# Starting the FFN before its last weight tiles are quantized, with a new quantizer and the tile stores in the load queue

**Profile.** The page is one execution under the profiler, slowest core; times in us unless marked ns, Lnnn a source line. Parts: engine busy times, 40 slices in busy tenths (PEclk is TensorE's granted clock), DMA queues, the critical chain, the costliest instruction groups (busy, mean ns, idle before and its releaser), DMA issues.

```text
span 1758.4 us, 22881 instructions; the slowest of 8 cores (1739.4 to 1758.4 us)
## 1 busy us (share of the span) xinstructions
PE 1270.7 (72%) x7494; PEld 426.4 (24%) x7494; DVE 844.4 (48%) x1137; ACT 841.1 (48%) x1022; POOL 311.7 (18%) x350
## 2 busy tenths in 40 slices
PE   2551544356418988789788977899889789998966
PEld 0120211011102222222222222222222234443422
DVE  2255736677873442563323372334233348754532
ACT  0662474487305665457566754687668601210100
POOL 1000000154120233020410212202220320101011
PEclk8775867555658989899899988999899989999988
DMA  9988797897642234343422326232623266765746
GB/s 256 303 232 225 248 287 218 251 308 239 231 166 74 84 99 130 113 132 92 101 92 97 102 93 178 90 91 73 156 84 108 66 182 210 182 177 157 203 142 169
DMA packets 146514, 283.07 MB, mean 161 GB/s; under 512 B 91744, under 2 KB 92000, under 8 KB 133088
## 3 DMA queue, kind: packets, MB, share of 16 engines
q1 hardware_dynamic: 137904, 260.12, 49.5%
q0 software_dynamic: 1584, 8.91, 3.1%
q10 hardware_dynamic: 6912, 12.59, 1.9%
HBM read 235.96 MB, written 33.55 MB: 153 GB/s over the span
## 4 chain that ended last, share of the span: by engine, by line
PE 45%; DVE 18%; issue 12%; DMA 12%; ACT 8%; POOL 3%; SPq 1%; DVEq 1%; ACTq 0%; POOLq 0%
PE ps_w L824 16%; PE ps_w L947 6%; DMA scr_w<-R 5%; ACT PT L695 4%; PE ps_sc L683 4%; PE ps_den L640 3%; PE ps_sc L824 3%; DVE S L633 2%; PE ps_sc L947 2%; DVE R L370 2%; PE ps_pv L651 2%; DMA R<-R 2%; DVE R L367 2%; DVE st L548 2%; DMA R<-wq 2%
## 5 line engine op out<-in xcount | busy, mean ns | idle before, releaser
L695 ACT ACTIVATE PT<-ps_sc,negM 128x1024 bf16<-128x1024 f32 (+3 forms) x640 | 592.0, 984 | 336.5 <-PE ps_sc L683 262.9
L824 PE MATMUL ps_w<-R,S 128*128 128x512 fp8e4 x1472 | 396.5, 398 | 67.2 <-DMA S<-scr_xq 31.7
L683 PE MATMUL ps_sc<-qn,khat 32*128 32x512 bf16 (+3 forms) x1280 | 176.5, 382 | 90.1 <-ACT PT L695 85.5
L947 PE MATMUL ps_w<-R 128*128 128x512 fp8e4 x640 | 176.5, 407 | 41.2 <-DMA R<-R 34.0
L824 PEld LDWEIGHTS ps_w<-R,S 128*128 128x128 bf16 x1472 | 121.9, 100 | 272.1 <-issue 177.0
L703 POOL TENSOR_TENSOR PT<-PT,tri 128x512 bf16<-128x512 bf16 x64 | 78.3, 1224 | 458.1 <-ACT PT L695 457.6
L843 DVE SCALAR_TENSOR_TENSOR R<-R,ps_w 128x512 f32<-128x512 f32 x92 | 63.1, 686 | 192.5 <-ACT R L837 192.5
L640 PE MATMUL ps_den<-PT,ones 128*32 128x512 bf16 (+3 forms) x1280 | 127.5, 388 | 29.5 <-POOL PT L708 16.3
L837 ACT ACTIVATE R<-ps_w,xsT 128x512 f32<-128x512 f32 x92 | 63.2, 687 | 158.2 <-PE ps_w L824 95.0
L370 DVE SCALAR_TENSOR_TENSOR R<-R,wthr 128x2048 fp8e4<-128x2048 f32 x48 | 113.2, 2358 | 51.9 <-DMA scr_w<-R 45.7
L708 POOL TENSOR_SCALAR PT<-PT,hflag_sb 128x512 bf16<-128x512 bf16 x64 | 108.4, 1694 | 110.4 <-ACT PT L695 110.3
(11 more groups left out here) (160 smaller groups left out, 1282.0 us busy)
## 6 DMA issues: line engine op xcount, KB each, us to landing
R<-scr_w SPq DMA_DIRECT2D x192, 512.0 KB, 4.3
R<-wffn SPq DMA_DIRECT2D x90, 1024.0 KB, 8.4
scr_w<-R ACTq DMA_DIRECT2D x48, 256.0 KB, 5.4
S<-xt POOLq DMA_DIRECT2D x7, 1024.0 KB, 14.9
R<-scr_x SPq DMA_DIRECT2D x12, 512.0 KB, 6.0
y<-R SPq DMA_DIRECT2D x12, 512.0 KB, 7.3
R<-wq SPq DMA_DIRECT2D x4, 1024.0 KB, 26.8
S<-xo SPq DMA_DIRECT2D x8, 512.0 KB, 3.7
```

The costliest lines, as they stand in the source:

```text
L683: t = pe(lambda e, j=j, gi=gi, tc=tc, kc=kc, stc=stc: e.matmul(ps_sc[:, j * 512 + stc:j * 512 + 512], khat[32 * j:32 * j + 32, kc:kc + 128 ...
L695: t = act(lambda e, hf=hf, pp=pp, stc=stc: e.activation(PTr[pp][:, 2 * hf:2 * hf + 2, stc:512], PSr[:, 2 * hf:2 * hf + 2, stc:512], AF.Exp ...
L824: t = pe(lambda e, c=c, b=b, kw=kk[w], i=i: e.matmul(wring.bufs[b], xqT[u % 2][:, i * 1024 + c * 128:i * 1024 + c * 128 + 128], wbuf[kw][: ...
L947: t = pe(lambda e, c=c, ic=ic, b=b, kw=kw, i=i: e.matmul(wring.bufs[b], hs.hqT[i][:, ic * 128:ic * 128 + 128], wbuf[kw][:, c * 512:(c + 1) ...
```

**Old kernel.**

- time, median of 3 runs (lowest to highest): 1756.94 us (1754.73 to 1763.59)
- profiled execution: its time, its span on the slowest core: 1760.0 us, 1758.4 us
- busy: TensorE, VectorE, ScalarE: 1270.7, 844.4, 841.1 us
- the chain that ended last, by engine: TensorE, VectorE, issue, DMA: 45%, 18%, 12%, 12%
- attention's matmuls (scores, sums, values) over all 320 steps, TensorE busy: 176.5 + 127.5 + 125.0 us
- a 1 MB weight tile, issue to landing, median: 8.4 us
- a quantized tile's store, issue to landing, median: 5.4 us

**Reference program.**

```python
def _weight_quant(w):                        # w_gate, w_up, w_down: 4096 x 1024 each
    scale = 1.0 / jnp.clip(jnp.mean(jnp.abs(w)), 1e-05)
    return jnp.clip(jnp.round(w * scale), -1.0, 1.0) / scale
def _act_quant(x):
    scale = 127.0 / jnp.clip(jnp.max(jnp.abs(x), axis=-1, keepdims=True), 1e-05)
    return jnp.clip(jnp.round(x * scale), -128.0, 127.0) / scale
def _bitlinear(x, w):
    return jnp.einsum('bsi,oi->bso', _act_quant(x), _weight_quant(w))
...
x = _layernorm(x + attention(x))             # 16 heads, 4096 rows, scores over 32 columns
gate = _silu(_bitlinear(x, w_gate)); up = _bitlinear(x, w_up)
x = _layernorm(x + _bitlinear(gate * up, w_down))
```

**Patch.** FFN is created when 89 of the 102 items are issued; the last 13, which quantize the third matrix's (w_down's) tiles, are issued between FFN's steps, and at the latest when a w_down tile is to be loaded. Each load of a quantized tile waits only for its own matrix's stores. Three tiles instead of two are kept per matrix (so 13 are read again), and the ring has 7 buffers instead of 6, plus one for the last tiles. The projections take 44 items instead of 60; attention takes 0.65 a step instead of 2 in 3 and later 1. The quantizer is now a multiplication by the reciprocal scale with a lower clamp into int8, and an upper clamp into fp8. Stores are issued by the sync engine, which also issues the loads.

```diff
-        NF, KEEP = 6, 2
-        fw = [rv(2048 * k, 2048) for k in range(NF)]
-        fq4 = [rv((12288, 12800, 16896)[k], 512) for k in range(3)]
+        NF, KEEP = 7, 3
+        fw = [rv(2048 * k, 2048) for k in range(NF)] + [rv(14336, 2048)]
+        qb = sb("qb", [128, 2048], F32)
+        fq4 = [qb[:, 512 * k:512 * k + 512] for k in range(3)]
         fq = [q.bitcast(FP8) for q in fq4]
-        fb = rv(13312, 1024).bitcast(BF16)
+        fi = qb[:, 1536:2048].bitcast(I8)
...
+        n_main = order.index(("quant", 2, 0))
+        n_mainl = loads.index(("quant", 2, 0))
+        n_sums = order.index(("sum", 2, 15))
...
         def stream_prefetch():
-            while st["load"] < len(loads) and slots:
-                k = slots.pop(0)
+            while st["load"] < len(loads):
+                main = st["load"] < n_mainl
+                free = slots if main else slots2
+                if not free or not (main or st["proj"] and st["item"] > n_sums):
+                    return
+                k = free.pop(0)
                 it = loads[st["load"]]
-                t_ld[it] = dma("sync", fw[k], src_of(it), qF[k], [s_free[k]])
+                t_ld[it] = dma("sync", fw[k], src_of(it), qF[k],
+                               [s_free[k]] + ([] if main else t_proj + [st["junk"]]))
...
                 t = dve(lambda e, k=k, a=a: e.tensor_scalar(
-                    fb, fw[k], wthr[:, 2 * a + 1:2 * a + 2], None, ALU.is_lt),
-                    [t_ld[key], st["scl"], st["fb"]])
-                t = st["fb"] = dve(lambda e, k=k, o=o, a=a: e.scalar_tensor_tensor(
-                    fq[o], fw[k], wthr[:, 2 * a:2 * a + 1], fb,
-                    ALU.is_gt, ALU.subtract, saturate=False), [t, t_fq[o]])
-
-                def out(a=a, b=b, o=o, t=t):
-                    t_fq[o] = dma("scalar", sW[8 * a + b // 2, :,
-                                               (b % 2) * 512:(b % 2) * 512 + 512],
-                                  fq4[o], qFo[o], [t])
-                    t_wready[a].append(t_fq[o])
-
-                stream_out(1)
-                outs.append(out)
+                    fi, fw[k], wscl[:, a:a + 1], -1.0, ALU.mult, ALU.max),
+                    [t_ld[key], st["scl"], st["fi"]])
+                t2 = st["fi"] = dve(lambda e, o=o: e.tensor_scalar(
+                    fq[o], fi, 1.0, None, ALU.min, saturate=False), [t, t_fq[o]])
             if kind != "sum" or b < 16 - KEEP:
                 s_free[k] = t
-                slots.append(k)
+                if k < NF and st["load"] < n_mainl:
+                    slots.append(k)
+                elif k in (4, NF):
+                    slots2.append(k)
             stream_prefetch()
+            if kind in ("keep", "quant"):
+                t_fq[o] = dma("sync", sW[8 * a + b // 2, :, (b % 2) * 512:(b % 2) * 512 + 512],
+                              fq4[o], qFo[o], [t2])
+                t_wready[a].append(t_fq[o])
...
-                stream_step()
-                if n % 4 == 1:
+                if n % 5 != 4:
                     stream_step()
...
-                t_wl[n] = dma("sync", wbuf4[k], sW[wlist[n]], qWf[k], w_free[k])
+                while wlist[n] >= 16 and st["item"] < len(order):
+                    stream_step()
+                t_wl[n] = dma("sync", wbuf4[k], sW[wlist[n]], qWf[k],
+                              w_free[k] + t_wready[wlist[n] // 8])
...
         def ffn():
             u = 0
-            t_f0.extend(t_wready[0] + t_wready[1] + t_wready[2])
-            t_f0.extend([(cV, cV.v), (cG, cG.v)])
+            t_f0.extend([(cV, cV.v), (cG, cG.v), (cA, cA.v)])
...
-            load_w(NW)
             while u < 8 and not att_over[0]:
                 while not try_prologue(u):
                     yield None
+                load_w(NW)
                 t_am = yield from up(u, setA)
...
         for part in attention():
-            n_part += 1
-            if st["item"] < len(order):
-                if n_part % 3 != 0 or n_part > 32:
-                    stream_step()
-                if st["item"] >= len(order):
-                    stream_out(0)
-            elif ffn_it[0] is None:
+            items += 0.2 if ffn_on[0] else 0.65
+            while items >= 1.0:
+                items -= 1.0
+                stream_step()
+            if st["item"] >= n_main and ffn_it[0] is None:
                 ffn_it[0] = ffn()
                 ffn_on[0] = True
```

More of the change, by code:

```diff
@@ L10 @@
 FP8 = mybir.dt.float8e4
+I8 = mybir.dt.int8
 AF = mybir.ActivationFunctionType
@@ L156, in build_nc @@
         ones32 = sb("ones32", [128, 32], BF16)
-        onesf = sb("onesf", [128, 128], F32)
         mhalf = sb("mhalf", [128, 1], F32)
@@ L160, in build_nc @@
         gcol = sb("gcol_sb", [128, 2], F32)
-        grow = sb("grow_sb", [128, 64], F32)
         hflag = sb("hflag_sb", [128, 1], F32)
@@ L167, in build_nc @@
         swb = sb("swb", [128, 3], F32)
-        wthr = sb("wthr", [128, 6], F32)
+        wscl = sb("wscl", [128, 3], F32)
         swgu = sb("swgu", [128, 1], F32)
@@ L207, in build_nc @@
         wv = rv(16640, 256).bitcast(BF16)
+        onesf = rv(16896, 128)
+        grow = rv(17024, 64)
         wq = S[:, 0:4096].bitcast(BF16)
@@ L234, in build_nc @@
         dma("sync", gcol[:], dgc, qS)
-        dma("sync", grow[:], dgr, qS)
+        dma("sync", grow, dgr, qS)
         t_small = dma("sync", hflag[:], dhf, qS)
@@ L242, in build_nc @@
         t_eps = pool(lambda e: e.memset(epsc[:], 1e-6))
-        pool(lambda e: e.memset(onesf[:], 1.0))
+        pool(lambda e: e.memset(onesf, 1.0))
         pool(lambda e: e.memset(ones32[:], 1.0))
@@ L266, in build_nc @@
             negM[:], negM[:], -1.01 * 0.125 * 8.0 * float(np.sqrt(32.0))), [t])
-        qF = [sem(f"qF{k}") for k in range(NF)]
+        qF = [sem(f"qF{k}") for k in range(NF + 1)]
         qFo = [sem(f"qFo{k}") for k in range(3)]
@@ L281, in build_nc @@
         for c5 in range(8):
-            n = (10, 5)[c5 % 2]
+            n = (7, 3)[c5 % 2]
             order += fill[:n]
@@ L298, in build_nc @@
         t_wready = [[] for _ in range(3)]
-        slots = list(range(NF))
-        slot_of, t_ld, s_free = {}, {}, [None] * NF
+        slots, slots2 = list(range(NF)), [NF]
+        slot_of, t_ld, s_free = {}, {}, [None] * (NF + 1)
         t_fq = [None] * 3
-        st = {"load": 0, "item": 0, "q": 0, "scl": None, "sum": [], "junk": None, "fb": None}
-        outs = []
+        st = {"proj": False, "load": 0, "item": 0, "q": 0, "scl": None, "sum": [], "junk": None, "fi": None}
         def stream_prefetch():
-            while st["load"] < len(loads) and slots:
-                k = slots.pop(0)
+            while st["load"] < len(loads):
[4 more added lines that the diff above has]
+                k = free.pop(0)
                 it = loads[st["load"]]
-                t_ld[it] = dma("sync", fw[k], src_of(it), qF[k], [s_free[k]])
+                t_ld[it] = dma("sync", fw[k], src_of(it), qF[k],
+                               [s_free[k]] + ([] if main else t_proj + [st["junk"]]))
                 slot_of[it] = k
                 st["load"] += 1
-        def stream_out(upto):
-            while len(outs) > upto:
-                outs.pop(0)()
         def stream_step():
@@ L351, in stream_step @@
                     t2 = pe(lambda e, w=w, a=a: e.matmul(
-                        wring.bufs[w][:, 0:1], onesf[:], wsum[:, a:a + 1], start=True, stop=True),
+                        wring.bufs[w][:, 0:1], onesf, wsum[:, a:a + 1], start=True, stop=True),
                         [t2, wring.free[w], t_const], True)
@@ L357, in stream_step @@
                     wring.give(w, t2)
[L358 to L361, removed]
+                    st["scl"] = dve(lambda e, a=a: e.reciprocal(
+                        wscl[:, a:a + 1], swb[:, a:a + 1]), [t2])
                     st["sum"] = []
@@ L525, in build_nc @@
         t_proj = [t_khat, t_v, t_q, (cT, cT.v), (cA, cA.v)]
+        st["proj"] = True
         t_wo = dma("gpsimd", woef, dwo, qWo, t_proj)
@@ L787, in prologue @@
                     sxq[ti * 128:ti * 128 + 128, :], qXt[i],
-                    [t_xqs[ti], xqT_free[k]] + t_f0 + t_proj)
+                    [t_xqs[ti], xqT_free[k]] + t_proj)
             sl = slice(2 * u, 2 * u + 2)
@@ L1005, in ffn @@
             setA.free = [list(t_f0), list(t_f0)]
-            setA.e_free = list(t_f0)
-            tg_free[:] = hm_free[:] = [(cV, cV.v)] * 2
-            hq_free[:] = [(cV, cV.v)] * 2
+            tg_free[:] = [(cV, cV.v)] * 2
             t = dve(lambda e: e.scalar_tensor_tensor(swgu[:], swb[:, 0:1], 0.5, swb[:, 1:2],
@@ L1015, in ffn @@
                     yield None
+                load_w(NW)
                 t_am = yield from up(u, setA)
+                if u == 0:
+                    setA.e_free = [(cV, cV.v)]
+                    hm_free[:] = hq_free[:] = [(cV, cV.v)] * 2
                 parts, out = quant_parts(u, setA, t_am)
@@ L1053, in build_nc @@
         RATE = 7.0
-        credit = 0.0
```

(14 more changed lines are left out.)

**Estimate beforehand.** Weight streaming was taken to bound the kernel until FFN starts, with TensorE behind it. From 1757 us, 75 for the earlier start and 18 for attention steps came off, 15 for gaps went on: 1679, forecast as 1680, range 1635 to 1725.

**Outcome.** Change in run time: -5.2%.

The changed kernel takes 1668.74 us at the median against 1757.56 us before: a ratio of 0.9482, 95% interval 0.9453 to 0.9511, 88.8 us less. 1680 us was forecast, in a range of 1635 to 1725.

A forecast was written before the change was run, and what follows sets the result against it.

The forecast's parts named there:

- streaming weights hold the kernel until FFN starts: Before FFN: weight streaming is the limit, DMA busy 0.76 to 0.94 at 240 to 311 GB/s, TensorE working about half.
- 19 MB less at 250 GB/s bring FFN's start forward by 75 us: Before FFN: about 19 MB leave the first stage, 76 us at 250 GB/s; 75 us taken, start about 452 us.
- VectorE loses most of its load: Before FFN: tiles at about 2.6 us, 35 instead of 48, so 177 us of VectorE fall to about 93.
- 14 more attention steps done ahead of FFN leave 18 us less: After FFN's start: 60 steps already issued instead of 46, each about 1.3 us of TensorE, some 18 us less.
- the late tiles cost 15 us: After FFN's start: 13 late tiles' 16 MB share the queue with FFN's weights; 15 us of new gaps allowed.
- the two terms: FFN's start 75 us earlier, and what follows it: 18 us less for attention steps, 15 us more for gaps.
- The rival: After FFN's start: each late tile holds TensorE 8.4 us, 109 us instead of 15, ending near 1773; slower given 0.06.
- Stores queued behind loads: Before FFN: a store queued behind loads may still hold the quantizer, as before the change (45.7 us).

**Why the prediction was right, and which terms of it were off.**

The main cause: the change removes time in which TensorE stands idle ahead of FFN, and the largest single part of the gain that a run measured is that of the new quantizer, which needs less of VectorE. With the old quantizer put back alone the changed kernel took 1706.61 us instead of 1668.74, that is 37.9 us of the 88.8 us gained in all. The old quantizer takes some 3.7 to 3.9 us of VectorE for a tile, the new one 2.8. The difference shows in two stages, attention before FFN and FFN's first pass up to its first down matmul: with the old quantizer VectorE had 19.7 and 15.4 us more to do in them, and by the median of the eight cores they were 17.7 and 12.9 us longer. The projections, with 17.7 us more of VectorE, were 3.1 us longer. The new quantizer also frees a tile's load buffer earlier; without that the kernel took 1673.60 us, 4.9 us more with overlapping intervals, so it is at most a small part.

The other parts: the deferral of the last 13 tiles behind FFN's start, together with the lighter projections, gives another 30 us (1698.43 us without both), and the stores' move from ScalarE's queue to the load queue 18 us (1686.40 us without it). The stores' part shows in the projections, 295.0 instead of 279.5 us by the median of the cores; how they cost that was not separated. The parts overlap: quantizer and stores put back together cost 49 us, not 56. What the third kept tile and the seventh load buffer bring, no run shows.

- **That streaming weights hold the kernel until FFN starts.** Right that the stage before FFN is where the time lies: TensorE's idle time ahead of FFN's first matmul fell from 304 to 219 us, of 96 us less idle in all. Wrong that DMA's bytes alone were the hold. With the new quantizer and stores (and the third kept tile and the seventh buffer), but as many items in the projections as before, the projections fell from 336 to 306 us, and DMA rose from 253 GB/s at a share of 0.87 to 274 at 0.95: before, DMA had been kept waiting. Bytes count too: fewer items shorten the projections either way, from 336 to 302 us with the old quantizer and stores and from 306 to 280 with the new. The prediction's own rows gave a hint: from 450 to 500 us DMA's share was down to 0.65, and VectorE was busy 43.66 of 50 us.

- **That 19 MB less at 250 GB/s bring FFN's start forward by 75 us.** This is the step that failed, in its reason and not in its size. The start moved from 532.7 to 469.2 us on the slowest cores, 63.5 us, and by 69.4 us at the median of the eight. But bytes account for at most half of that: with all of those bytes moved, and the quantizer and the stores of before, FFN began at 502.0 us, 31 us earlier. Turned round, the new quantizer and stores (with the third kept tile and the seventh buffer) and no tile deferred brought it to 478.1 us, 55 us earlier. That the sum had the right size for this term is luck: the part of the change that it left out brought more by itself than the part that it counted.

- **That VectorE loses most of its load, at about 2.6 us a tile instead of 3.7.** The size for a tile was near: the two operations took 1447 and 1386 ns on average, 1280 and 1228 ns in the median. The Trainium skill (VectorE: DVE Perf Modes, "The perf-mode tier table") gives an f32 operation on one tensor and a scalar twice the rate of an f32 operation on two tensors, 1227 against 2293 ns for 2048 elements. The trace agrees: 1280 against 2351 ns in the median, the latter with one f32 tensor and one of bf16. But VectorE did not lose most of its load: ahead of FFN it was busy 312 us before and 241 us after, and in attention alone 0.70 of the time against 0.71. And the cheaper tile stood beside the sum and not in it, although it was the largest part of the gain that a run measured.

- **That 14 more attention steps done ahead of FFN leave 18 us less, and the late tiles cost 15 us.** From FFN's first matmul to the end the kernel took 1225.7 us before and 1196.7 after: 29 us less (22 at the median of the cores), where these two terms gave 3. In FFN's first pass, with the 13 late tiles, which are quantized after FFN's start, TensorE idled 9 us more than before (23.7 against 14.3), and in the long middle stage, up to the last score matmul, 23 us less (84.2 against 107.3). In the middle stage the idle time went down with the attention steps done ahead: by the median of the cores 101 us with 41 steps, 107 and 98 us with 47 and 46, 84 with 60 and 77 with 80. No run separates how it came to that.

- **The errors of the two terms cancelled in part:** the start came 11.5 us less early than forecast, and what follows was 26 us shorter than forecast; hence 1680 forecast and 1669 measured.

- **The rival, that each late tile, sharing FFN's queue, holds TensorE for a whole landing, 109 us:** it did not come about. In the changed kernel TensorE waited once for FFN's weights around the late tiles, 10.5 us at the very first load.

- **Stores queued behind loads:** they do land later, 8.9 us after issue instead of 5.4, but the quantizer waited less for them, 27.9 us instead of 45.7. With the stores back in ScalarE's queue alone, those waits rose again to 45.5 us up to 460 us. Their sum alone does not tell the pace, though: with the new quantizer and stores but nothing deferred and the old paces, they were 41.3 us up to 600 us and FFN still began 55 us earlier than before.

- **What the early start needs.** Undoing only the deferral gave 1693.70 us, undoing only the lighter projections 1701.43 us, both 1698.43 us. Lighter projections without the deferral move the items into the stage in which attention runs alone, which grew from 189 to 239 us; the deferral without lighter projections starts FFN at 440.9 us, but leaves TensorE idle longer in the projections (162 against 143 us) and ahead of FFN's first weights (30.1 against 10.5 us).

**What to carry to other kernels.**

When a background stream of loads and conversions runs beside the main work, ask which of its parts sets its pace before pricing it in bytes: here a DMA share of 0.87 at 253 GB/s still left room, and rose to 0.95 at 274 GB/s once the conversion and its stores were cheaper. The answer can differ by stage: the stores cost in the projections, the conversion in attention alone. In this kernel, moving work behind the start of the next stage paid only together with a lighter stage ahead; a change of the pace and a change of the cut belong together. The start of the next stage is not the goal either: the run with the earliest FFN start, 440.9 us, took 33 us longer than the changed kernel.

**What the runs showed of the hardware that was not expected.**

VectorE's operations on one tensor took longer beside GpSimd's masks (the operations that mask attention's exponentials), and the masks beside them. From the changed kernel's timeline of VectorE (start us, us, what) in attention alone:

```profile
321.71 1.98 DVE L372 TENSOR_SCALAR qb<-R,wscl 128x2048 int8<-128x2048 f32 x1
323.87 1.45 DVE L375 TENSOR_SCALAR qb<-qb 128x2048 fp8e4<-128x2048 int8 x1 [0.17 <-DVE qb L372]
...
327.79 1.23 DVE L375 TENSOR_SCALAR qb<-qb 128x2048 fp8e4<-128x2048 int8 x1 [0.93 <-DMA scr_w<-qb]
...
330.13 3.34 DVE L635 RECIPROCAL S<-S 128x512 f32<-128x512 f32 x1
```

And of GpSimd:

```profile
320.50 2.11 POOL L705 TENSOR_TENSOR PT<-PT,tri 128x512 bf16<-128x512 bf16 x1
322.90 2.88 POOL L710 TENSOR_SCALAR PT<-PT,hflag_sb 128x512 bf16<-128x512 bf16 x1 [0.29 <-ACT PT L697]
331.96 1.15 POOL L705 TENSOR_TENSOR PT<-PT,tri 128x512 bf16<-128x512 bf16 x1 [6.18 <-ACT PT L697]
...
336.33 2.11 POOL L705 TENSOR_TENSOR PT<-PT,tri 128x512 bf16<-128x512 bf16 x1
```

With masks running beside it the quantizer's first operation took 1.98 us, against a median of 1.28; the second took 1.23 us with GpSimd idle and 1.45 beside a mask. The mask at 331.96 us, beside the reciprocal, took 1.15 us; the same mask beside the quantizer 2.11. The Trainium skill (GPSIMD Engine Reference, "Specifications") says that GpSimd shares its memory interfaces with VectorE, with contention when VectorE runs in a two-port mode or reads two tensors; these rows agree for the one-tensor operations. In attention alone of the run without the deferral TensorE waited 32.0 us for the masks of line 710.

The second operation, from int8 to fp8, took 1228 ns in the median for 2048 elements, hardly less than the 1280 ns of the one that reads f32: a source of a quarter of the bytes did not make it faster.
